# The last network of a gated block: values by pairs, fewer filler matmuls, a down projection ordered by parts of the output

**Trace summary.** One profiled execution on the slowest core, in us unless ns is written; L12 is line 12 of the kernel. 1 busy time (PEld: TensorE's weight loads), 2 busy tenths in 40 slices (PEclk: granted clock), 3 DMA queues, 4 the chain that ended last, 5 costly groups with the idle time before them and its releaser, 6 DMA issues.

```text
span 132.9 us, 1955 instructions
## 1 busy us (share of the span) xinstructions
PE 113.7 (86%) x582; PEld 81.7 (61%) x582; DVE 113.7 (86%) x330; ACT 82.0 (62%) x161; POOL 33.1 (25%) x58
## 2 busy tenths in 40 slices
PE   6999989999999999999999999875999930069990
PEld 4777867457656787887665777764888500046670
DVE  5788989799998999969969698889698999798972
ACT  3345385827765867698337053476768999990830
POOL 2005801240348900033000295635011040101000
PEclk9999999999999999999999999999999997557998
DMA  4898000000229933232000000000000000000004
GB/s 127 249 406 360 32 0 0 0 0 5 79 94 305 351 107 94 90 79 79 0 5 0 0 0 2 0 0 5 2 0 0 0 2 0 0 0 0 0 5 158
DMA packets 4413, 8.76 MB, mean 66 GB/s; under 512 B 417, under 2 KB 1825, under 8 KB 4146
## 3 DMA queue, kind: packets, MB, share of 16 engines
q1 hardware_dynamic: 4400, 8.63, 19.0%
q10 hardware_dynamic: 2, 0.00, 0.0%
HBM read 8.07 MB, written 0.56 MB: 65 GB/s over the span
## 4 chain that ended last, share of the span: by engine, by line
PE 58%; DVE 20%; issue 9%; ACT 5%; POOL 4%; DVEq 0%; POOLq 0%; ACTq 0%
PE bank L1502 8%; PE bank L1451 6%; PE bank L1453 6%; PE bank L1456 5%; PE bank L1482 4%; PE bank L1329 4%; DVE amax_u L1193 3%; PE bank L1355 3%; DVE amax_g L1193 3%; PE bank L1349 2%; PE bank L1350 2%; PE bank L1686 2%; DVE hidden L1238 2%; PE bank L1335 2%; DVE nx L1243 2%
## 5 line engine op out<-in xcount | busy, mean ns | idle before, releaser
L582 ACT ACTIVATE hidden<-bank 128x512 f32<-128x512 f32 x32 | 18.5, 595 | 15.7 <-PE bank L1456 15.6
L1329 PE MATMUL bank<-zero 128*128 128x256 f16 x112 | 17.8, 314 | 11.7 <-ACT ng L730 10.2
L1329 PEld LDWEIGHTS bank<-zero 128*128 128x128 f16 x112 | 12.2, 112 | 15.6 <-ACT ng L730 11.0
L1451 PE MATMUL bank<-xhi,we_hi 128*128 128x512 f32 x32 | 17.1, 533 | 0.0
L1453 PE MATMUL bank<-xhi,we_lo 128*128 128x512 f32 x32 | 12.6, 394 | 0.0
L428 POOL TENSOR_TENSOR rstd<-var,neg_half 128x4 f32<-128x4 f32 x7 | 7.1, 1014 | 20.6 <-DVE var L786 20.5
L1456 PE MATMUL bank<-xlo,we_hi 128*128 128x512 f32 x32 | 12.0, 396 | 0.0
L1502 PE MATMUL bank<-hidden,wexp 128*128 128x512 f32 x24 | 11.9, 592 | 0.0
L441 POOL TENSOR_TENSOR we_lo<-wexp,we_hi 128x256 fp32r<-128x256 f32 (+1 forms) x8 | 8.0, 1006 | 11.8 <-DVE gate L957 8.6
L1028 DVE TENSOR_TENSOR low_parts<-hidden,high_parts 128x512 fp32r<-128x512 f32 x12 | 9.5, 789 | 0.9 <-ACT high_parts L588 0.8
L1022 DVE TENSOR_TENSOR hidden<-hidden,q_exp 128x512 f32<-128x512 f32 x12 | 8.8, 745 | 0.8 <-DMA q_exp<-gates 0.5
(11 more groups left out here) (282 smaller groups left out, 293.1 us busy)
## 6 DMA issues: line engine op xcount, KB each, us to landing
wexp<-in_experts SPq DMA_DIRECT2D x2, 1024.0 KB, 9.2
q_exp<-gates SPq DMA_DIRECT2D x6, 256.0 KB, 3.2
q_soft<-gates SPq DMA_DIRECT2D x6, 256.0 KB, 3.4
wq<-in_lpbq SPq DMA_DIRECT2D x1, 576.0 KB, 11.2
stream<-in_x SPq DMA_DIRECT2D x2, 256.0 KB, 4.5
xn<-gates SPq DMA_DIRECT2D x1, 512.0 KB, 6.2
x<-gates SPq DMA_DIRECT2D x1, 512.0 KB, 7.0
pa<-in_packa SPq DMA_DIRECT2D x1, 325.5 KB, 3.1
```

Of the source, the lines that this page charges most:

```text
L582: act.activation(ge[p % NB][:, :], bank[4 + p % NB][:, :], ACT.Gelu).then_inc(gelu_done, 1)
L1329: mm(bank[b][:, 0:256], zero16[:, 0:128], zero16[:, 0:256], start=True, stop=True)
L1451: mm(out_, w_hi[e][:, k], half(xhi, h), start=True, stop=False)
```

**Starting point.**

| | before |
|---|---|
| median of 3 runs (lowest to highest) | 134.69 us (134.51 to 135.24) |
| the profiled execution's own time | 134.73 us |
| its span in the trace | 132.9 us |
| busy: TensorE, VectorE, ScalarE, GpSimd | 113.7, 113.7, 82.0, 33.1 us |
| mean granted TensorE clock | 0.957 of full speed |

**Computes.**

```python
def act_qdq(x):                                   # 16 bits, one scale for the whole tensor
    scale = jnp.maximum(jnp.max(jnp.abs(x)) / 32767.0, 1e-12)
    return jnp.clip(jnp.round(x / scale), -32768.0, 32767.0) * scale

x = x + tanh(g_xattn[0]) * L0_xattn(layernorm(x), ctx)      # attention
x = x + tanh(g_ffn[0])   * L0_ffn(layernorm(x))             # 8 experts, top 2
x = x + tanh(g_xattn[1]) * L1_xattn(layernorm(x), ctx)      # linear attention
# the last network, on n = layernorm(x):
n    = act_qdq(n)
up   = act_qdq(n @ lpbq_dequant(w_up).T)          # weights of 4 bits, scale per block of 32
gate = act_qdq(n @ lpbq_dequant(w_gate).T)
sig  = clip(round(sigmoid(gate) * 65536), 0, 65535) / 65536
gate = act_qdq(gate * sig)
o    = act_qdq(gate * up)
out  = x + tanh(g_ffn[1]) * (o @ lpbq_dequant(w_down).T)
```

**Change tried.** In the stage of the input's integers, two of five fillers ahead of the matmul with the diagonal go. The second half's `nx` is written by ScalarE in two pairs, and VectorE makes its low parts in two pairs, where each was one operation of 512 columns. In the down projection VectorE makes the first chunk's first half in two pieces of 256 columns, and TensorE multiplies them one by one. `tscale`, which was computed ahead of these pieces, comes behind the low parts. The low parts and the matmuls are reordered: the first part of the output is summed to its end first, then the second, then the third.

```diff
--- before.py
+++ after.py
@@ -363,6 +363,15 @@
         def operand(c, h):
             whole = c * HALVES + h < WHOLE
             return half(gate_rows[c] if whole else o_hi[:, c, :], h)
+
+        FIRST_HALVES = ((0, 256), (256, 256))
+        DOWN_PIECES = [(0, at, width) for at, width in FIRST_HALVES] + [(c, 0, HT) for c in range(1, IC)]
+        LOW_ORDER = (4, 3, 5)
+
+        def high_operand(c, h, upto=HT):
+            if h == 1:
+                return ohi_ready, c + 1
+            return ohi_dve, (1 if upto < HT else 2) if c == 0 else c + 2
 
         GU = [(c, h) for h in range(HALVES) for c in range(IC)]
 
@@ -678,7 +687,8 @@
             for h in range(HALVES):
                 act.wait_ge(xT_mm, 5 + h)
                 act.activation(half(xhi, h), bank[6 + h][:, :], ACT.Copy, scale=mul["x"][:, :]).then_inc(xq_ready, 1)
-            act.activation(half(nx, 1), bank[7][:, :], ACT.Copy, scale=mul["x"][:, :]).then_inc(n_ready, 1)
+            for k in range(TPB):
+                act.activation(pair(half(nx, 1), k), pair(bank[7], k), ACT.Copy, scale=mul["x"][:, :]).then_inc(n_ready, 1)
 
             for n, (c, h) in enumerate(GU):
                 act.wait_ge(g_read, n + 1)
@@ -1209,17 +1219,14 @@
             scaled(floor["g"], mul["x"], QMIN_SCALE, steps[0])
             dve.wait_ge(xT_ready, 3)
             n = step(dve.tensor_scalar(half(nx, 0), half(y0, 0), mul["x"][:, :], None, ALU.mult))
-            def low_steps(h):
-                if h == 0:
-                    dve.wait_ge(dve_step, n)
-                else:
-                    dve.wait_ge(n_ready, 1)
-                dve.wait_ge(xq_ready, h + 1)
-                dve.tensor_tensor(half(xlo, h), half(nx, h), half(xhi, h).bitcast(f32), ALU.subtract)\
-                    .then_inc(nx_ready, 1)
-
-            low_steps(0)
-            low_steps(1)
+            dve.wait_ge(dve_step, n)
+            dve.wait_ge(xq_ready, 1)
+            dve.tensor_tensor(half(xlo, 0), half(nx, 0), half(xhi, 0).bitcast(f32), ALU.subtract).then_inc(nx_ready, 1)
+            dve.wait_ge(xq_ready, 2)
+            for k in range(TPB):
+                dve.wait_ge(n_ready, k + 1)
+                dve.tensor_tensor(pair(half(xlo, 1), k), pair(half(nx, 1), k), pair(half(xhi, 1), k).bitcast(f32),
+                                  ALU.subtract).then_inc(nx_ready, 1)
             for n in range(IC * HALVES):
                 product_max("g", n)
             dve.wait_ge(g_read, IC * HALVES)
@@ -1299,18 +1306,19 @@
             dve.wait_ge(floor_o_ready, 1)
             multiplier("o")
 
-            dve.tensor_scalar(tscale[:, :], step_raw["o"][:, :], unit["o"][:, :], tg[:, G_FFN1:G_FFN1 + 1],
-                              ALU.mult, ALU.mult)
             dve.wait_ge(mul_ready["o"], 1)
-            for c in range(IC):
-                whole = half(n4[:, c, :], 0)
-                link(dve.tensor_scalar(whole, half(og[:, c, :], 0), mul["o"][:, :], None, ALU.mult))
-                dve.tensor_copy(operand(c, 0), whole).then_inc(ohi_dve, 1)
-            for n in range(WHOLE, IC * HALVES):
+            for c, at, width in DOWN_PIECES:
+                piece = half(n4[:, c, :], 0)[:, at:at + width]
+                link(dve.tensor_scalar(piece, half(og[:, c, :], 0)[:, at:at + width], mul["o"][:, :], None, ALU.mult))
+                dve.tensor_copy(operand(c, 0)[:, at:at + width], piece).then_inc(ohi_dve, 1)
+            for n in LOW_ORDER:
                 c, h = n // HALVES, n % HALVES
-                dve.wait_ge((ohi_dve, ohi_ready)[h], c + 1)
+                dve.wait_ge(*high_operand(c, h))
                 dve.tensor_tensor(half(o_lo[:, c, :], h), half(n4[:, c, :], h), operand(c, h).bitcast(f32),
                                   ALU.subtract).then_inc(olo_ready, 1)
+            step(dve.tensor_scalar(tscale[:, :], step_raw["o"][:, :], unit["o"][:, :], tg[:, G_FFN1:G_FFN1 + 1],
+                                   ALU.mult, ALU.mult))
+            dve.wait_ge(dve_step, steps[0])
             dve.wait_ge(x4T_ready, HALVES)
             for n, k in enumerate(PARTS):
                 dve.wait_ge(dn_mm, n + 1)
@@ -1634,7 +1642,7 @@
 
             keep_warm(1, 10)
             normalised_residual(0)
-            keep_warm(1, 5)
+            keep_warm(1, 3)
             pe.wait_ge(diag_ready, 1)
             mm(bank[0][:, 0:128], ones[:, 0:128], diag[:, :], start=True, stop=True).then_inc(xmax_mm, 1)
             keep_warm(1, 4)
@@ -1652,7 +1660,7 @@
                     elif k == 1:
                         mm(bank[n][:, :], wT_lo[:, w, :], half(xhi, h), start=False, stop=False)
                     else:
-                        pe.wait_ge(nx_ready, h + 1)
+                        pe.wait_ge(nx_ready, 1 + TPB * h)
                         mm(bank[n][:, :], wT_hi[:, w, :], half(xlo, h), start=False, stop=True).then_inc(gu_mm, 1)
 
             pe.wait_ge(wT_split, IC)
@@ -1667,7 +1675,7 @@
                 gu_passes(c, h, (0, 1, 2), True)
 
             pe.wait_ge(wp_ready, 1)
-            pe.wait_ge(n_ready, 1)
+            pe.wait_ge(n_ready, TPB)
             for h in range(HALVES):
                 mm(bank[6 + h][:, :], ident[:, :], half(xT, h), start=True, stop=False)
                 mm(bank[6 + h][:, :], wp_t[:, :], aoT[h], start=False, stop=True).then_inc(x4T_mm, 1)
@@ -1676,19 +1684,29 @@
             pe.wait_ge(amax_ready["o"], 1)
             keep_warm(0, 16)
             pe.wait_ge(x4T_ready, HALVES)
-            for n in range(IC * HALVES):
-                c, h = n // HALVES, n % HALVES
-                w = 2 * IC + c
-                pe.wait_ge((ohi_dve, ohi_ready)[h], c + 1)
-                for m in (range(1), range(1, len(PARTS)))[h]:
-                    dst, k = part_bank(m), PARTS[m]
-                    if n < WHOLE:
-                        mm(dst, wT[:, w, :], gate_rows[c][:, k], start=c == 0, stop=False)
-                    else:
-                        last = three(dst, wT_hi[:, w, :], wT_lo[:, w, :], o_hi[:, c, k], o_lo[:, c, k],
-                                     False, c == IC - 1, (olo_ready, n - WHOLE + 1))
-                        if c == IC - 1:
-                            last.then_inc(dn_mm, 1)
+            def down_native(c, h, m):
+                for at, width in (FIRST_HALVES if c == h == 0 else ((0, PARTS[m].stop - PARTS[m].start),)):
+                    k = slice(PARTS[m].start + at, PARTS[m].start + at + width)
+                    pe.wait_ge(*high_operand(c, h, at + width))
+                    mm(part_bank(m)[:, at:at + width], wT[:, 2 * IC + c, :], gate_rows[c][:, k],
+                       start=c == 0 and at == 0, stop=False)
+
+            def down_split(c, h, m):
+                w, k = 2 * IC + c, PARTS[m]
+                pe.wait_ge(*high_operand(c, h))
+                last = three(part_bank(m), wT_hi[:, w, :], wT_lo[:, w, :], o_hi[:, c, k], o_lo[:, c, k],
+                             False, c == IC - 1, (olo_ready, LOW_ORDER.index(c * HALVES + h) + 1))
+                if c == IC - 1:
+                    last.then_inc(dn_mm, 1)
+
+            down_native(0, 0, 0)
+            for m in (1, 2):
+                down_native(0, 1, m)
+            down_native(1, 0, 0)
+            down_split(2, 0, 0)
+            for m in (1, 2):
+                for c in (1, 2):
+                    down_split(c, 1, m)
 
 
 def kernel(**inputs):
```

**Outcome.** Change in run time: -0.46%.

| | before | after |
|---|---|---|
| median (lowest to highest), 18 runs each | 134.70 us (134.38 to 135.62) | 134.19 us (133.72 to 134.62) |
| ratio, 95% interval | | 0.9954 (0.9937 to 0.9970) |
| the profiled execution's own time | 134.73 us | 134.62 us |
| its span | 132.9 us | 132.9 us |

The kernel is 0.46% faster by this ratio, which is 0.62 of 134.70 us; the medians as they stand differ by 0.51 us, which its interval holds too (0.40 to 0.85 us). All ratios are taken over executions in the faster of two states; one execution, at 136.70 us in the first experiment, was in the slower. The two spans are equal all the same: the profiled execution of after was the slowest of its 18, and its operation that writes the diagonal, ahead of which nothing was changed, starts 0.62 us later than before's (93.43 against 92.81 us). So the two traces are compared by intervals from common events.

What follows compares the result with a forecast made beforehand. The prediction took TensorE's queue to bound the diagonal and VectorE the changed down projection. Minus 0.22 us, about nothing from the pairs and minus 0.25 us made minus 0.47 us: 134.2 us, range 133.75 to 134.75.

Steps and rivals of the forecast that it cites:

- The fillers: At the diagonal: TensorE's queue is the bound, so two fillers fewer start the diagonal's matmul earlier; minus 0.22 us.
- The pairs: Second half's low parts: gate maxima begin an estimated 0.2 us earlier, but the last gate product decides; about nothing gained.
- The down projection: Down projection: first output part over 1 us sooner, VectorE's 0.82 us idle goes, VectorE becomes the bound; minus 0.25 us.

Runs made afterwards that it cites:

- the first experiment: The kernel before with only the fillers ahead of the diagonal's matmul cut from five to three; 134.78 us, ratio 0.9994.

**Why the prediction was right, and where it was off.**

It forecast 134.2 us, as the sum of minus 0.22 us at the diagonal, nothing from the pairs and minus 0.25 us in the down projection, with VectorE as the bound there. The median came to 134.19 us, but the sum that the traces show is larger, 0.64 us against 0.47: 0.22 from the fillers, 0.08 from the pairs and 0.34 in the down projection. One step missed and one term was too small, so that the agreement of the forecast with the median to 0.01 us is luck; 18 runs of the kernel after scatter by 0.9 us.

**The main cause** of the gain of 0.46%, by the traces 0.56 of 0.64 us, is that two waits went from the serial path: VectorE's wait of 0.82 us for the first part of the down projection, which is worth 0.34 us after what VectorE got in exchange, and two filler matmuls, 0.22 us, that stood in TensorE's queue ahead of the matmul with the diagonal. With the down projection alone changed the first combining came 5.34 us after the last reciprocal, as after (5.33) and not as before (5.67); with the fillers alone changed the multiplier of x came 1.25 us after the diagonal, as after, and not 1.47. The times of these two kernels alone (ratios to before 0.9994 and 0.9988) have intervals of 0.2 to 0.3% on each side and show neither; the intervals between events in the traces do.

**The fillers: right.** The chain of waits showed 0.11 us a filler and the diagonal written long before they ended. Two less gave 0.22 us, and the serial chain of maxima kept it: from the first gate maximum to the last reciprocal 26.27 us in both kernels.

**The pairs: the step failed.** Where the second half's values are written by ScalarE, and their low parts made by VectorE, in two pairs of 256 columns, the prediction said that VectorE would begin the maxima of the gate products 0.2 us earlier and gain nothing, as the chain showed VectorE idle for 0.15 us ahead of the sixth maximum, so that TensorE decided there. Both halves are off. The first maximum came only 0.08 us earlier (2.61 us after the reciprocal of x, before 2.69): two pairs take ScalarE 0.84 us where one operation took 0.69, and VectorE 0.76 where one took 0.69. And these 0.08 us were kept, since the six maxima started at an even 0.60 us in both kernels. The chains before and then after, start, us on the chain and what:

```profile
97.05 2.75 DVE amax_g L1193 x5
99.81 0.15 issue
99.96 0.69 DVE amax_g L1193
```

```profile
96.61 0.76 DVE xlo L1228 x2
97.37 2.83 DVE amax_g L1203 x5
100.20 0.08 issue
100.28 0.69 DVE amax_g L1203
```

Before, the first maximum starts at 96.97 and the sixth at 99.96 us; after, at 97.29 and 100.28: 2.99 us in both. Each operation stands with 0.68 us and the next starts 0.60 us behind it, so the chain's count of what is left over ("issue", 0.15 before and 0.08 after) is no idle time of the engine. TensorE's last pass of the sixth product shows the same from the other side:

```profile
99.34 0.40 PE L1656 MATMUL bank<-xlo,wT_hi 128*128 128x512 f32 x1
```

```profile
99.73 0.40 PE L1664 MATMUL bank<-xlo,wT_hi 128*128 128x512 f32 x1
```

It starts 5.06 us after the reciprocal of x before and 5.05 after, and the sixth maximum all the same 0.08 us sooner (5.60 against 5.68). VectorE was the bound at the sixth maximum. No kernel had the pairs alone. The 0.08 us also hold the swapped order of two waits of VectorE, for the high parts first and for the values second; with that order and no pairs the first maximum came 2.75 us after the reciprocal, so the pairs themselves are worth an estimated 0.14 us (2.75 - 2.61).

**The down projection: the mechanism was right, the size too small.** VectorE became the bound: its rows run without a wait from the first piece to the last combining, and TensorE's last pass ends at 129.54 + 0.28 = 129.82 us, 0.13 us ahead of the last combining:

```profile
127.84 0.40 PE L1363 MATMUL bank<-we_lo,wT_hi 128*128 128x512 f32 x1
...
129.54 0.28 PE L1363 MATMUL bank<-we_lo,wT_hi 128*128 128x256 f32 x1
```

The first of these rows ends the first part of the output at 127.84 + 0.40 = 128.24 us, 4.68 us after the reciprocal of o, where it was 5.56 before (128.41 + 0.39 = 128.80 us): 0.88 us sooner, not the more than 1 us of the prediction, but 0.65 us ahead of the first combining. The third part was complete 0.93 us after the first combining began, where 0.75 was forecast, still in time.

The prediction put the first combining at 128.65 us, 5.41 us after the reciprocal; it came after 5.33. The price of making the first chunk's first half in two pieces of 256 columns was estimated at 0.3 us and was 0.33: VectorE took 3.22 us from the reciprocal to its first low part (123.56 to 126.78 us), where it took 2.89 before, and 2.89 with all of the change but that half made in one operation. From there to the first combining it took 2.11 us, where the sum has 1.97 for the low parts and 0.25 for the scale: the sum added whole records, but the engine starts the next operation about 0.08 us before the record of the last one ends (the low parts stand with 0.69 us and start 0.61 apart), and the third low part, which before began as ScalarE's last high part ended (127.40 and 126.74 + 0.63 = 127.37 us), now finds that high part done (127.99 and 127.06 + 0.63 = 127.69).

**What the prediction did not look at** is which parts of the tail's change carry the gain. The new order and the earlier start of TensorE work on the same wait: with the products and the low parts in their old order, chunk by chunk, and all the rest of the change 0.18 of 0.34 us were gained, and the new order adds 0.16. The pieces themselves cost: with the first half made in one operation the first combining came 0.25 us and the last 0.15 us sooner than after, with a median of 133.84 us, though the intervals of the ratios to before (0.9906 to 0.9953, and after 0.9937 to 0.9970) overlap. And moving the output's scale (`tscale`) behind the low parts was not tried alone. Ahead of the pieces the scale cost 0.06 us (the first piece started 0.25 us after the reciprocal before and 0.19 after); behind the low parts it holds the first combining for 0.30 us (128.59 to 128.89). Left in front it might bring the first combining an estimated 0.24 us sooner, but the last by no more than the 0.13 us by which TensorE's last pass is ahead of it; no run shows it.

The page "VectorE: DVE Perf Modes" of the Trainium skill, in its section on the TRN2 errata, says that an operation whose source lies in SBUF pays a fixed extra latency per instruction, and advises tiles of at least 512 elements. The traces agree: half the columns took 0.35 instead of 0.48 us for the scaling and 0.29 instead of 0.43 us for the cast.

**What to carry to other kernels.**

When a change takes a wait away from an engine, add up what that engine must still do up to the same event: the gain is what this leaves of the wait (0.34 of 0.82 us here). A split into pieces pays only if the piece starts something that sets the end; here, with the new order, TensorE's earlier start did not, and VectorE paid 0.33 us. For gains of a few tenths of a microsecond compare intervals between common events in the traces, as the times scatter by more than that.

**What was not expected of the hardware.**

The granted clock of TensorE was at 0.50 of full speed (1.2 of 2.4 GHz) when the 40 fillers ahead of the down projection began, behind some 10 us in which the engine was idle: at 117.56 us in the kernel before, at 117.88 after. It rose again at another moment in each trace, though the fillers were the same. Stretches of 1 us in the kernel before and then after, with length, busy us (and instructions) of TensorE, its weight loads, VectorE, ScalarE and GpSimd, the granted clock and the DMA:

```profile
121.00:122.00 1.00, 1.00 (x9) 0.78 (x7) 1.00 (x2) 0.00 (x0) 0.00 (x0) 0.74 0.00 0
122.00:123.00 1.00, 0.77 (x8) 0.47 (x6) 0.41 (x3) 0.00 (x0) 0.36 (x1) 1.00 0.00 0
```

```profile
121.00:122.00 1.00, 1.00 (x7) 0.70 (x5) 1.00 (x2) 0.00 (x0) 0.00 (x0) 0.50 0.00 0
122.00:123.00 1.00, 1.00 (x7) 0.64 (x6) 0.72 (x2) 0.00 (x0) 0.15 (x1) 0.50 0.00 0
123.00:124.00 1.00, 1.00 (x10) 0.90 (x9) 0.62 (x3) 0.25 (x1) 0.20 (x1) 0.95 0.00 0
```

In the profiled execution of after the fillers ran at the lower clock until about 123 us and ended late. The next rows of TensorE show them holding its queue until the first product at 124.78 us, 0.35 us after its operand was written (124.14 + 0.29 = 124.43):

```profile
124.67 0.27 PE L1337 MATMUL bank<-zero 128*128 128x256 f16 x1
124.78 0.60 PE L1691 MATMUL bank<-q_exp,wT 128*128 128x256 f32 x2
```

With the down projection alone changed the clock was back at 1.00 by 121 us, and the first product started 1.03 us after the reciprocal of o instead of 1.22. The end was the same, because VectorE was the bound.
